# Loading the 16-bit counts in every pass of a graph layer, in blocks of 128 rows, instead of storing fp16 copies once

## What was changed

Loads of a count block take all 128 rows of it, not 125. `count_halves` and the stores to it are gone. Passes 1 to 3 load the 16-bit counts of the 20 streamed blocks again, and ScalarE converts each in place, three blocks ahead of the step that it is in; TensorE waits for the conversion in all passes. The conversion covers 128 partitions.

```diff
         loaded = [sem(f"loaded{k}") for k in range(RESIDENT + STREAMED)]
-        stored = [sem(f"stored{k}") for k in range(STREAMED)]
...
-        def kept(j):
-            return 16 * ((j - RESIDENT) // STREAMED + 1)
+        def halved_by(p, j):
+            return j + 1 if p == 0 else T + (p - 1) * (T - RESIDENT) + j - RESIDENT + 1
...
                 if j >= RESIDENT + STREAMED:
 
                     sp.wait_ge(multiplied, j - STREAMED + 1)
-                    sp.wait_ge(stored[place(0, j) - RESIDENT], kept(j - STREAMED))
-                sp.dma_start(counts[0:P, place(0, j), 0:N], g.count_cells[j * 128:j * 128 + P, :]).then_inc(loaded[place(0, j)], 16)
-            for j in range(RESIDENT, T):
-                sp.wait_ge(stored[place(0, j) - RESIDENT], kept(j))
+                sp.dma_start(counts[:, place(0, j), 0:N], g.count_cells[j * 128:(j + 1) * 128, :]).then_inc(loaded[place(0, j)], 16)
             for p in range(1, 4):
                 for j in range(RESIDENT, T):
...
                     sp.wait_ge(multiplied, before_it + 1)
-                    sp.dma_start(blocks[0:P, place(p, j), 0:N], g.count_halves[j * 128:j * 128 + P, :]).then_inc(loaded[place(p, j)], 16)
+                    sp.dma_start(counts[:, place(p, j), 0:N], g.count_cells[j * 128:(j + 1) * 128, :]).then_inc(loaded[place(p, j)], 16)
...
-                if p == 0:
-                    pe.wait_ge(halved, j + 1)
-                elif j >= RESIDENT:
-                    pe.wait_ge(loaded[place(p, j)], there(p, j))
+                if p == 0 or j >= RESIDENT:
+                    pe.wait_ge(halved, halved_by(p, j))
...
-            def halve(j):
-
-                at = place(0, j)
-                act.wait_ge(loaded[at], there(0, j))
-                nc.scalar.copy(blocks[0:P, at, 0:N], counts[0:P, at, 0:N]).then_inc(halved, 1)
-                if j >= RESIDENT:
-                    act.wait_ge(halved, j + 1)
-                    act.dma_start(g.count_halves[j * 128:j * 128 + P, :], blocks[0:P, at, 0:N]).then_inc(stored[at - RESIDENT], 16)
+            def halve(p, j):
+
+                at = place(p, j)
+                act.wait_ge(loaded[at], there(p, j))
+                nc.scalar.copy(blocks[:, at, 0:N], counts[:, at, 0:N]).then_inc(halved, 1)
...
-                    if p == 0 and j + AHEAD < T:
-                        halve(j + AHEAD)
+                    if j + AHEAD < T and (p == 0 or j + AHEAD >= RESIDENT):
+                        halve(p, j + AHEAD)
```

More of the change, by code:

```diff
@@ L1787, in _ @@
         def _(act):
-            def halve(j):
-                at = place(0, j)
-                act.wait_ge(loaded[at], there(0, j))
-                nc.scalar.copy(blocks[0:P, at, 0:N], counts[0:P, at, 0:N]).then_inc(halved, 1)
-                if j >= RESIDENT:
-                    act.wait_ge(halved, j + 1)
-                    act.dma_start(g.count_halves[j * 128:j * 128 + P, :], blocks[0:P, at, 0:N]).then_inc(stored[at - RESIDENT], 16)
+            def halve(p, j):
+                at = place(p, j)
+                act.wait_ge(loaded[at], there(p, j))
+                nc.scalar.copy(blocks[:, at, 0:N], counts[:, at, 0:N]).then_inc(halved, 1)
             AHEAD = 3
             for j in range(AHEAD):
-                halve(j)
+                halve(0, j)
             for p in range(4):
@@ L3265, in build @@
         g.count_cells = dram("count_cells", (T * 128, N), U16)
-        g.count_halves = dram("count_halves", (T * 128, N), F16)
         g.weight_cells = dram("weight_cells", (T * 128, N))
```

## The computation

```python
def gcn_conv(x, src, dst, W, b, n):
    h = x @ W
    deg = jnp.zeros((n,), h.dtype).at[dst].add(1.0)
    dinv = jax.lax.rsqrt(jnp.maximum(deg, 1e-12))
    norm = dinv[src] * dinv[dst]
    msg = h[src] * norm[:, None]
    return jax.ops.segment_sum(msg, dst, num_segments=n) + b
...
h = jax.nn.relu(gcn_conv(x, src, dst, W1, b1, n))      # 256 -> 128
z = jax.nn.relu(gcn_conv(h, src, dst, W2, b2, n))      # 128 -> 64
h = jax.nn.relu(gcn_conv(z, src, dst, W3, b3, n))      # 64 -> 128
x_hat = gcn_conv(h, src, dst, W4, b4, n)               # 128 -> 256
```

## The kernel as it stood

| | before |
|---|---|
| median of 3 runs | 4288.77 us (4287.16 to 4289.62) |
| profiled execution | 4281.67 us, span 4279.8 us |
| TensorE busy | 3244.3 us (76%) |
| VectorE busy | 1734.1 us (41%) |
| ScalarE busy | 864.9 us (20%) |
| GpSimd busy | 2334.0 us (55%) |
| DMA, mean over the span | 106 GB/s |
| mean granted TensorE clock | 0.831 |

### One profiled run, no edit

How to read it: one execution, slowest core, us unless ns; L and a number is a source line. 1 busy time by engine, 2 the same in 40 slices (tenths; PEclk the granted TensorE clock), 3 DMA queues, 4 the chain that set the end, 5 groups by cost and what they waited for, 6 DMA issues and landing times.

```text
span 4279.8 us, 49226 instructions
## 1 busy us (share of the span) xinstructions
PE 3244.3 (76%) x16263; PEld 2248.3 (53%) x16264; DVE 1734.1 (41%) x4522; ACT 864.9 (20%) x2111; POOL 2334.0 (55%) x1881
## 2 busy tenths in 40 slices
PE   3999965475556669579820799999799888887798
PEld 2555553353224655478710688888445333333565
DVE  8443345734325347521070111223443444444344
ACT  0666631213221000123330011000212000000111
POOL 5877888884434455057767566665000177775121
PEclk9999987777778769679955899999899865555699
DMA  8562222122434443457732434432021533335432
GB/s 291 171 190 28 5 6 6 1 17 61 116 129 119 123 125 98 136 155 214 213 60 9 136 137 152 136 123 90 29 94 51 154 108 105 105 104 132 124 114 78
DMA packets 287398, 454.16 MB, mean 106 GB/s; under 512 B 168164, under 2 KB 214158, under 8 KB 273445
## 3 DMA queue, kind: packets, MB, share of 16 engines
q1 hardware_dynamic: 119258, 283.49, 20.3%
q0 software_dynamic: 161712, 132.19, 17.0%
q10 hardware_dynamic: 6200, 35.63, 2.1%
HBM read 317.37 MB, written 133.26 MB: 105 GB/s over the span
## 4 chain that ended last, share of the span: by engine, by line
PE 49%; DMA 15%; POOL 13%; DVE 10%; issue 6%; ACT 2%; DVEq 2%; SPq 2%; ACTq 0%; PEldq 0%; POOLq 0%; PEld 0%
PE g_acc L2171 13%; POOL g3g_got L1162 7%; POOL weight_cells L1114 5%; DMA g_blocks<-count_halves 5%; PE same_scores L941 4%; PE f2m_pR L2854 4%; DMA g_blocks<-count_cells 3%; PE f3e_pH L3184 3%; PE f2m_pR L2826 3%; PE f3e_pY L3193 2%; DMA f1e_xs<-table,f_node 2%; PE g_acc L1721 2%; PE same_scores L945 2%; DMA g3g_got<-relations,g3g_idx 2%; DMA weight_cells<-added_weight,added_row 2%
## 5 line engine op out<-in xcount | busy, mean ns | idle before, releaser
L1114 POOL DMA_INDIRECT weight_cells<-added_weight,added_row x391 | 626.8, 1603 | 481.0 <-DMA weight_cells<-added_weight,added_row 323.5
L478 POOL DMA_INDIRECT count_cells<-cells_count,added_row x391 | 649.5, 1661 | 167.5 <-issue 116.8
L1162 POOL DMA_INDIRECT g3g_got<-relations,g3g_idx x416 | 399.7, 961 | 547.9 <-ACTq L98 421.4
L2171 PE MATMUL g_acc<-g_H,g_blocks 125*125 125x256 f32 x2500 | 555.4, 381 | 124.7 <-DMA g_blocks<-weight_cells 124.1
L2171 PEld LDWEIGHTS g_acc<-g_H,g_blocks 125*125 125x125 f32 x2500 | 467.2, 188 | 193.9 <-issue 124.5
L1175 PE MATMUL g3g_pp<-g3g_got,g3g_hot 128*125 128x256 f32 x832 | 443.4, 649 | 98.6 <-DMA g3g_got<-relations,g3g_idx 86.1
L2082 POOL DMA_INDIRECT slots_dram<-sort_rec,sort_row x392 | 378.4, 965 | 235.3 <-issue 114.0
L1175 PEld LDWEIGHTS g3g_pp<-g3g_got,g3g_hot 128*125 128x125 f32 x832 | 195.2, 286 | 347.0 <-DMA g3g_got<-relations,g3g_idx 341.9
L1201 DVE TENSOR_TENSOR X<-X,g3g_pp 125x256 f32 x416 | 175.4, 422 | 290.6 <-PE g3g_pp L1175 249.7
L956 ACT ACTIVATE same_same<-same_scores 128x128 bf16<-128x128 f32 (+7 forms) x392 | 255.1, 651 | 165.6 <-PE same_scores L945 157.3
L2223 DVE SCALAR_TENSOR_TENSOR g_tmp<-g_acc,dinv,g_b 125x256 f32<-125x256 f32 x50 | 24.2, 484 | 562.1 <-PE g_acc L2171 562.1
(11 more groups left out here) (730 smaller groups left out, 5486.4 us busy)
## 6 DMA issues: line engine op xcount, KB each, us to landing
g_blocks<-weight_cells SPq DMA_DIRECT2D x50, 1562.5 KB, 6.8
g_blocks<-count_halves SPq DMA_DIRECT2D x60, 762.9 KB
weight_cells<-edges_stripe POOLq DMA_DIRECT2D x25, 1562.5 KB
f1e_w<-in_L_ffn_w SPq DMA_DIRECT2D x68, 512.0 KB, 5.3
relations<-f2m_ys SPq DMA_DIRECT2D x25, 896.0 KB
count_cells<-edges_XT ACTq DMA_DIRECT2D x25, 781.2 KB, 19.4
g_blocks<-count_cells SPq DMA_DIRECT2D x25, 762.9 KB
f_w<-in_L_ffn_w SPq DMA_DIRECT2D x16, 1024.0 KB, 8.5
```

Of the source, the lines that this page charges most:

```text
L478: pool.indirect_dma_start(out=rows, out_offset=bass.IndirectOffsetOnAxis(ap=g.cell_row[:, t:t + 1], axis=0), in_=g.cell_count[:, t:t + 1], ...
L1114: pool.indirect_dma_start(out=rows, out_offset=bass.IndirectOffsetOnAxis(ap=g.cell_row[:, t:t + 1], axis=0), in_=g.cell_weight[:, t:t + 1] ...
L1162: pool.indirect_dma_start(out=got[:, j, :], out_offset=None, in_=table[:, :], in_offset=bass.IndirectOffsetOnAxis(ap=idx[:, n:n + 1], axis ...
L2171: last = nc.tensor.matmul(acc[0:P, i % 3, 0:D], blocks[0:P, i % BLOCKS, t * P:(t + 1) * P], H[p][0:P, t, :], start=(t == 0), stop=(t == T ...
```

## On the chip

New time over old: 0.9428, so faster.

| | before | after |
|---|---|---|
| median | 4287.54 us (4278.93 to 4289.62, 8 runs) | 4040.92 us (4036.19 to 4045.22, 8 runs) |
| ratio, 95% interval | | 0.9428 [0.9417, 0.9438] |
| span of the profiled execution | 4279.8 us | 4041.9 us |
| mean granted TensorE clock | 0.831 | 0.852 |
| stores of fp16 copies, 763 KB each | 20 | 0 |

The kernel is 5.7% faster, 247 us. The time forecast was 4098 us, with a range down to 4050 us: the gain came out 56 us larger than forecast, and the time lies just outside the range.

A forecast was written before the change was run, and what follows sets the result against it. The prediction took loads to set layer 1's pace, with pass 3 nearly bound by TensorE. Passes of 180, 95, 105 and 140 us save about 191 us, everything behind shifting whole: 4289 - 191 = 4098 us, range 4050 to 4165.

The forecast's parts named there:

- Loads of 128 rows would be nearly twice as fast: Layer 1 count-block loads: 781 KB in about 3.5 us at about 235 GB/s, against 6.4 us for 763 KB.
- The removed stores were counted as a gain: Pass 0 of layer 1: 20 stores go, part of its fall from 305 to about 180 us.
- The conversions hide: Later passes of layer 1: 60 added ScalarE conversions of 2.8 us, 56 us per pass, stay under TensorE's and VectorE's time.
- the path feared for the slower side: Passes 1 to 3: load, conversion and transposed tile in series on ScalarE lose 20 to 30 us each; 4330 us, slower 0.02.
- GpSimd would not bind: Before the expert gathers: GpSimd's additions end earlier too; if only GpSimd binds, gain stops near 135 us, 4154 us.
- TensorE's own time as the floor: Layer 1 passes: TensorE's busy time before, 160 us in pass 0, taken as what remains once loads are faster.
- The sum: Layer 1 passes fall from 305, 129, 133, 144 to 180, 95, 105, 140 us: about 191 us less.
- The start of pass 0: Pass 0 of layer 1: the start of the sort, priced at 20 us, added to TensorE's 160 for about 180 us.

## Review

### Why the time fell further than predicted

**What made the kernel faster: the rows of a load.** The loads of 125 rows bound the first three passes of layer 1 at 122 to 124 GB/s. With the change's loads put back to 125 rows and nothing else, the kernel took 4199.5 us instead of 4040.9; with 128 rows alone, the fp16 copies still stored and loaded, it took 4038.3 us, all of the gain of 247 us. With 126 rows it took 4038.2, with 127 rows 6192.9. This order (127 far worse than 125, 126 as good as 128 in time) can't come from the number of bytes; it fits how a load is divided. With 127 rows and no other traffic DMA is busy for 0.06 of 16 engines, one engine, at 26 GB/s. The kernel before shows the same at the end of layer 1's loads, when GpSimd's additions are over and its 125-row loads run nearly alone (stretch, length, busy times, clock, then DMA share and GB/s):

```profile
1719.00:1725.00 6.00, 4.95 (x29) 2.91 (x29) 1.74 (x6) 0.28 (x1) 0.00 (x0) 1.00 0.32 133
```

0.32 of 16 engines is five. And in the same 4 us near the start of pass 0, with several loads in flight and GpSimd idle, DMA moved 389 GB/s with 128 rows, 335 with 126, 125 with 125 and 23 with 127: for 16, 14, 5 and 1 engines that is 24, 24, 25 and 23 GB/s each. The Trainium skill states this rule: "DMA: Bandwidth & Descriptors", in the section "Why a DMA increments its semaphore by 16 and not by 1", says that a load issued from SyncE or ScalarE is cut over the largest number of engines, 16 at most, that divides the slowest dimension (here the rows) of source and destination, and gives 127 partitions as the case of one engine. These runs agree with it at all four row counts (127 is prime, 125 is 5 times 25, 126 is 14 times 9). The counts are read from shares and rates; no view here shows each engine.

**Loads of 128 rows would be nearly twice as fast: right in kind, off in size.** They were forecast at about 3.5 us each (235 GB/s, as in layer 2) and landed in a median of 4.4 us (781 KB, about 180 GB/s for one load); with several in flight they moved 389 GB/s together. This was enough to take them off the critical path, where the exact size no longer matters: with the stores kept, DMA moved 254 GB/s in pass 0 and the pass was not longer.

**The removed stores were counted as a gain: only half right.** Without them but with 125-row loads the kernel gained 85 us (4284.6 to 4199.5). Beside 128-row loads they are worth nothing (4038.3 us with them, 4040.9 without). Two parts of the change compete for the same 247 us, and the rows alone take all of it.

**The conversions hide: right, with fast loads.** ScalarE went from 0.3 to 55.0 us busy in pass 1, and the pass lasts 83 us with or without them. With 125-row loads passes 2 and 3 got 9 and 7 us longer than before (142 and 151 us against 133 and 144), and a wait appeared that the kernel before doesn't have in these passes: TensorE stood for ScalarE's copies of transposed tiles for 31.2 us in pass 2 and 11.3 us in pass 3, while ScalarE stood for loads in front of its conversions. That is the path feared for the slower side (load, conversion and tile copy in series, 20 to 30 us in each of passes 1 to 3). It exists, at about a third of that size, only where loads are late, and not in pass 1, where ScalarE copies no tiles. No run moved the conversions to prove that this wait is worth the 16 us.

**GpSimd would not bind: right.** Its last addition before the gathers started 227 us earlier. The additions' waits on their own transfers fell from 323.5 to 110.4 us over the whole kernel; with 125-row loads and no stores they were 249.1 us, with 128-row loads and the stores 119.6, so the rows made most of it. GpSimd was idle for 118.2 us before the first gather, and the layers behind shifted by what layer 1 gained, within the spread of the runs.

**The term that was mis-sized: TensorE's own time as the floor.** This is the step that failed. The sum forecast 180, 95, 105 and 140 us for the four passes, 520 in all, and they took 154, 83, 94 and 136, 467 in all: 53 of the 57 us by which the forecast of 4098 us was too high. It took TensorE's busy time from the trace of before for pass 0, 160 us, and its figures for passes 1 and 2 lie above the 82 and 99 us that TensorE was busy there. Those were times at a granted clock of 0.74 to 0.76. With the waits for loads gone, the clock was granted at 0.93 to 0.94 and the same work took 123, 62 and 79 us, 77 us less. What the sum added for waits in these passes was 28 us too little (TensorE was idle for 31, 21 and 15 us, not 20, 13 and 6), which hid part of the error. The rows of before could have told it: pass 3 ran at 0.98, and 160, 82 and 99 us scaled by 0.76/0.98 and 0.74/0.98 give 124, 63 and 75 us, as an estimate.

The clock follows the loads and not the other way round: with 125-row loads and no stores it was 0.75 and 0.74 again in passes 1 and 2, and with 126 rows 0.95 and 0.94. The two levels are 1.2 and 2.4 GHz, and a block of pass 1 shows both. First the kernel with 127-row loads (granted clock 0.50 in this stretch), in the timeline of TensorE (start, duration, and in brackets the idle time before and what ended it):

```profile
1911.13 4.18 PE L1715 MATMUL g_acc<-XN,g_blocks 125*128 125x192 bf16 x25 [26.27 <-ACT g_blocks L1786]
```

Then the same 25 matmuls in the kernel after (granted clock 1.00), in the same view:

```profile
1210.76 2.22 PE L1715 MATMUL g_acc<-XN,g_blocks 125*128 125x192 bf16 x25 [0.91 <-DVE g_some L1853]
1212.82 0.25 PE L1734 MATMUL g_acc<-g_heavy_rows,heavier_target_hot 128*128 128x192 bf16 x1
1213.88 2.22 PE L1715 MATMUL g_acc<-XN,g_blocks 125*128 125x192 bf16 x25 [0.82 <-DVE g_some L1853]
```

4.18 us behind a wait of 26 us, 2.22 us where the waits are under 1 us. The last fence also shows what holds TensorE in pass 1 now, which is neither the clock nor the loads: the blocks shown wait for VectorE to read the accumulator, and a block comes every 2.9 to 3.1 us, the time in which VectorE goes once through its nine instructions for a block.

The start of pass 0, priced at 20 us, was of the right size: 25 us passed from its first block until the fourth one began, in which TensorE was idle for 11. Before it had been 73 us, since the sort's inputs are loaded behind nine slow blocks (VectorE waited 72.9 us for them, and 23.0 after).

### What to carry to other kernels

Look at the row count of every large load before anything else: in these runs loads of 126 rows moved at 0.86 of the rate of 128, loads of 125 at a third of it and loads of 127 at a sixteenth. If the DMA rate stands still over stages with different work while the share of busy engines stays low, suspect that the loads are badly divided, not too large, and try another row count. And when a wait is about to go away, don't take TensorE's busy time from a stretch at a low granted clock as the floor: scale it by the clock of a stretch in which like matmuls ran with few waits, then ask which engine binds next.

### What the runs showed of the hardware that was not expected

- Indirect additions of GpSimd were slowed by the badly divided loads: in pass 0 they waited 146.7 us for their own transfers beside 125-row loads and stores and 28.4 us beside 128-row loads, although the DMA rate was higher then (151 against 122 GB/s). One such wait took 14.7 us on average beside 125-row loads and stores, 7.2 beside 125-row loads alone, 8.8 beside 127-row loads (28 GB/s in all), 4.9 beside 128-row loads and stores and 3.2 beside 128-row loads. Why is not shown.
- Two thirds more traffic in pass 0 cost nothing: 254 GB/s with the stores kept against 151 GB/s without, both in 154 us.
- A load of 128 rows (781 KB) landed in a median of 4.4 us, about 180 GB/s, while several in flight moved 389 GB/s together. With 126 rows it was 335 GB/s, with 125 rows 125 and with 127 rows 23: three rows fewer cost two thirds of the rate, two rows fewer a seventh.
